# Loading the odd down rows once and splitting the raw gate and up buffer, in a Perceiver block with a mixture of experts

## The edit

The 64 odd down rows are loaded into the upper half of the raw tile alone. ScalarE copies them from there into both halves of the high part, in two instructions beside the one for the first 128 rows. The low part of these rows is made for the upper half alone, and the fifth matmul of a down block works on 64 rows, partitions 64 to 127. The raw gate and up buffer has the gate weights in its first half and the up weights in its second, where before the two alternated within each of the four chunks; the split tiles keep their form. The overflow block, which reads the raw buffers, follows: its group that holds the rest of gate and the first of up is done in two halves of 64 columns.

```diff
-        raw_gu = [flat(wT[n])[:, 0:2 * NC * FI].rearrange("p (c i) -> p c i", c=NC) for n in ("wq", "wk")]
+        raw_gu = [flat(wT[n])[:, 0:2 * NC * FI].rearrange("p (s c i) -> p s c i", s=2, c=NC) for n in ("wq", "wk")]
...
+        def gate_and_up(t):
+            return t[:, :, :].rearrange("p c (s i) -> p s c i", s=2)
...
             def load_gu(x, dst, q):
 
                 for s, w in ((0, Wg), (1, Wu)):
-                    sp.dma_start(dst[:, :, s * FI:(s + 1) * FI], w[bass.ds(x, 1)].rearrange("o (p c) i -> (o p) c i", c=NC)).then_inc(q, DMA)
+                    sp.dma_start(dst[:, s, :, :], w[bass.ds(x, 1)].rearrange("o (p c) i -> (o p) c i", c=NC)).then_inc(q, DMA)
 
             def load_d(x, dst, q):
                 w = Wd[bass.ds(x, 1)].rearrange("o i d -> (o i) d")
                 sp.dma_start(dst[:, 0, :], w[FI - P:FI, :]).then_inc(q, DMA)
-                for half in range(2):
-                    sp.dma_start(dst[half * F2:(half + 1) * F2, 1, :], w[0:F2, :]).then_inc(q, DMA)
+                sp.dma_start(dst[F2:P, 1, :], w[0:F2, :]).then_inc(q, DMA)
...
                 terms = [(a[pa][:, 0, tokens], w[pw][:, 0, :]) for pa, pw in PARTS]
-                terms += [(a[0][:, 1, tokens], w[part][:, 1, :]) for part in range(2)]
+                terms += [(a[0][:, 1, tokens], w[0][:, 1, :]), (a[0][F2:P, 1, tokens], w[1][F2:P, 1, :])]
                 terms += [(ac[pa][:, x.par, tokens], cw[pw][:, :]) for pa, pw in PARTS]
...
-                pe.wait_ge(sv["c_w_loaded"], (k + 1) * (8 * DMA))
+                pe.wait_ge(sv["c_w_loaded"], (k + 1) * (7 * DMA))
                 for j in range(3):
                     for s in range(1 if j == 1 else 2):
                         for c in range(NC):
-                            o = 2 * P if j else s * P
-                            lhsT = raw_gu[0][:, c, o:o + P] if j < 2 else raw_c[:, s, c, :]
-                            last = nc.tensor.matmul(g_bank[j][:, s * P:(s + 1) * P], lhsT, xn1T[:, c, :],
-                                                    start=(c == 0), stop=(c == NC - 1))
+                            dst, g, u = g_bank[j][:, s * P:(s + 1) * P], raw_gu[0][:, 0, c, :], raw_gu[0][:, 1, c, :]
+                            if j == 0 and s == 1:
+                                pieces = [(dst[0:F2, :], g[:, P:FI]), (dst[F2:P, :], u[:, 0:F2])]
+                            else:
+                                pieces = [(dst, (g[:, 0:P], u[:, F2:FI], raw_c[:, s, c, :])[j])]
+                            for rows, lhsT in pieces:
+                                last = nc.tensor.matmul(rows, lhsT, xn1T[:, c, :], start=(c == 0), stop=(c == NC - 1))
...
                 for j in range(3):
                     rhs = raw_d[0][:, j, :] if j < 2 else raw_cd
-                    last = nc.tensor.matmul(y_bank[0][:, :], act_a[:, j, 0:P], rhs, start=(j == 0), stop=(j == 2))
+                    rows = slice(F2, P) if j == 1 else slice(0, P)
+                    last = nc.tensor.matmul(y_bank[0][:, :], act_a[rows, j, 0:P], rhs[rows], start=(j == 0), stop=(j == 2))
...
             def gu_hi(x):
                 act.wait_ge(gu_loaded[x.par], (x.half + 1) * (2 * DMA))
-                last = copy(gu[x.par][0][:, :, :], raw_gu[x.par])
+                last = copy(gate_and_up(gu[x.par][0]), raw_gu[x.par])
...
             def d_hi(x):
-                act.wait_ge(d_loaded[x.par], (x.half + 1) * (3 * DMA))
+                act.wait_ge(d_loaded[x.par], (x.half + 1) * (2 * DMA))
                 act.wait_ge(sg["y0_full"], x.e - 1 + CREDIT)
                 act.wait_ge(sg["y1_full"], x.e - 1 + CREDIT)
-                last = copy(dn[x.par][0][:, :, :], raw_d[x.par])
+                hi, raw = dn[x.par][0], raw_d[x.par]
+                copy(hi[:, 0, :], raw[:, 0, :])
+                copy(hi[0:F2, 1, :], raw[F2:P, 1, :])
+                last = copy(hi[F2:P, 1, :], raw[F2:P, 1, :])
...
             def gu_lo(x):
                 dve.wait_ge(sg["whi_done"], x.e + 1 + CREDIT)
-                last = lo(gu[x.par], raw_gu[x.par], lambda t: t[:, :, :])
+                last = lo(gu[x.par], raw_gu[x.par], gate_and_up)
...
             def d_lo(x):
                 dve.wait_ge(sg["dhi_done"], x.e + 1 + CREDIT)
-                last = lo(dn[x.par], raw_d[x.par], lambda t: t[:, :, :])
+                lo(dn[x.par], raw_d[x.par][:, 0, :], lambda t: t[:, 0, :])
+                last = lo(dn[x.par], raw_d[x.par][F2:P, 1, :], lambda t: t[F2:P, 1, :])
```

## The program it belongs to

```python
def _moe(x2d, Wg, Wu, Wd, cw):
    g = jnp.einsum('th,ehi->eti', x2d, Wg)
    u = jnp.einsum('th,ehi->eti', x2d, Wu)
    a = jax.nn.silu(g) * u * cw.T[:, :, None]
    return jnp.einsum('eti,eih->th', a, Wd)

x = hidden_states.reshape(T, H)
w, sel = _routing(x, gate_w)                      # the best 4 of 32 experts for each token
rows = jnp.arange(T)[:, None]
cw_large = jnp.zeros((T, NUM_EXPERTS), x.dtype).at[rows, sel].add(w)
cw_small = jnp.zeros((T, NUM_CHUNK), x.dtype).at[rows, sel // GROUP].add(w)
large = _moe(x, Wg, Wu, Wd, cw_large)             # Wg, Wu: 32 x 512 x 192, Wd: 32 x 192 x 512
small = _moe(x, cWg, cWu, cWd, cw_small)          # cWg, cWu: 16 x 512 x 128, cWd: 16 x 128 x 512
return (large + SMALL_SCALE * small).reshape(B, S, H)
```

## Baseline

| | before |
|---|---|
| median of 3 runs | 629.35 us (628.06 to 631.97) |
| the profiled execution's own time | 628.32 us |
| its span in the trace | 626.3 us |
| TensorE matmul, busy | 557.9 us (89%) |
| TensorE weight load, busy | 480.2 us (77%) |
| VectorE busy | 409.5 us (65%) |
| ScalarE busy | 293.2 us (47%) |
| GpSimd busy | 253.1 us (40%) |
| granted TensorE clock, mean | 0.962 |
| DMA | 93.54 MB, mean 149 GB/s |
| DMA packets | 94960, of them 64381 under 2 KB |

### Profiler output for the unedited kernel

One profiled execution on the slowest core, in us unless ns is written; L12 is line 12 of the kernel. 1 busy time (PEld: TensorE's weight loads), 2 busy tenths in 40 slices (PEclk: granted clock), 3 DMA queues, 4 the chain that ended last, 5 costly groups with the idle time before them and its releaser, 6 DMA issues.

```text
span 626.3 us, 13892 instructions
## 1 busy us (share of the span) xinstructions
PE 557.9 (89%) x4734; PEld 480.2 (77%) x4735; DVE 409.5 (65%) x817; ACT 293.2 (47%) x487; POOL 253.1 (40%) x211
## 2 busy tenths in 40 slices
PE   3799999999999995139999999999999999999972
PEld 3485877868687673139999999999899899998961
DVE  2436566767676666756788658757887678875631
ACT  1333333323242321126768555747677676774510
POOL 5000012122121222451476566565765656656342
PEclk9899999999999999559999999999999999999987
DMA  9810321303111000655988998889888899778452
GB/s 247 228 59 19 104 82 41 120 2 119 53 66 52 2 35 35 185 147 148 237 213 229 203 260 218 211 176 266 221 206 218 196 258 250 203 214 195 104 123 27
DMA packets 94960, 93.54 MB, mean 149 GB/s; under 512 B 30589, under 2 KB 64381, under 8 KB 94928
## 3 DMA queue, kind: packets, MB, share of 16 engines
q1 hardware_dynamic: 81232, 76.26, 42.6%
q0 software_dynamic: 13696, 16.85, 14.0%
HBM read 85.66 MB, written 18.40 MB: 166 GB/s over the span
## 4 chain that ended last, share of the span: by engine, by line
PE 77%; DVE 5%; DMA 5%; issue 4%; ACT 4%; POOL 2%; SPq 1%; ACTq 0%; DVEq 0%; POOLq 0%
PE bank L948 12%; PE bank L910 11%; PE bank L743 9%; PE tpair L685 6%; PE bank L712 6%; PE bank L922 5%; PE pair L922 5%; PE pair L910 5%; PE bank L773 4%; PE bank L735 2%; DMA xn<-in_L_attn_w_k_dram 2%; PE pair L762 2%; PE bank L726 2%; PE tpair L884 2%; PE bank L792 1%
## 5 line engine op out<-in xcount | busy, mean ns | idle before, releaser
L610 POOL DMA_INDIRECT out_dram<-ctx_sb,back x64 | 124.7, 1949 | 111.3 <-DMA out_dram<-ctx_sb,back 56.5
L597 POOL DMA_INDIRECT ctx_sb<-xn_scratch,idx x64 | 72.3, 1130 | 34.2 <-issue 25.1
L520 POOL TENSOR_TENSOR rstd<-vare,neghalf 128x1 f32<-128x1 f32 x24 | 13.4, 560 | 161.3 <-DVE vare L1187 161.1
L910 PE MATMUL bank<-xT_hi,gu_hi 128*128 128x208 f32 x256 | 73.2, 286 | 4.4 <-DVE probs_buf L1443 4.4
L910 PE MATMUL bank<-xT_hi,gu_lo 128*128 128x208 f32 x256 | 70.8, 277 | 0.0
L910 PE MATMUL bank<-xT_lo,gu_hi 128*128 128x208 f32 x256 | 70.8, 276 | 0.0
L910 PEld LDWEIGHTS bank<-xT_hi,gu_hi 128*128 128x128 f32 x256 | 49.8, 194 | 5.4 <-DVE probs_buf L1443 4.3
L571 POOL DMA_INDIRECT list_scratch<-entry,slot x32 | 31.9, 998 | 48.5 <-issue 22.7
L910 PEld LDWEIGHTS bank<-xT_hi,gu_lo 128*128 128x128 f32 x256 | 49.8, 195 | 0.0
L910 PEld LDWEIGHTS bank<-xT_lo,gu_hi 128*128 128x128 f32 x256 | 49.8, 195 | 0.0
L884 PE MATMUL tpair<-ident,ctx_sb 128*128 128x128 f32 x128 | 27.7, 283 | 19.8 <-DMA ctx_sb<-xn_scratch,idx 19.8
(11 more groups left out here) (226 smaller groups left out, 1542.9 us busy)
## 6 DMA issues: line engine op xcount, KB each, us to landing
wvT<-in_L_ffn_Wd_dram SPq DMA_DIRECT2D x33, 256.0 KB
wvT<-in_L_ffn_Wd_dram SPq DMA_DIRECT2D x66, 128.0 KB
ctx_sb<-in_ctx_dram SPq DMA_DIRECT2D x8, 1024.0 KB, 5.2
wqT<-in_L_ffn_Wg_dram SPq DMA_DIRECT2D x17, 384.0 KB
wqT<-in_L_ffn_Wu_dram SPq DMA_DIRECT2D x17, 384.0 KB
wkT<-in_L_ffn_Wg_dram SPq DMA_DIRECT2D x16, 384.0 KB
wkT<-in_L_ffn_Wu_dram SPq DMA_DIRECT2D x16, 384.0 KB
woT<-in_L_ffn_cWg_dram SPq DMA_DIRECT2D x17, 256.0 KB, 4.9
```

What stands on the lines that cost most here:

```text
L597: return nc.gpsimd.indirect_dma_start(dst, None, xn_dram, bass.IndirectOffsetOnAxis(ap=at, axis=0), bounds_check=B * S - 1, oob_is_err=False)
L610: return nc.gpsimd.indirect_dma_start(of, bass.IndirectOffsetOnAxis(ap=at, axis=0), src, None, bounds_check=B * S - 1, oob_is_err=False, c ...
L910: last = nc.tensor.matmul(dst, lhsT(pw, c), xT[px][:, c, x.par, :], start=(c == 0 and n == 0), stop=(c == NC - 1 and n == 2))
```

## A guess before measuring

The prediction took TensorE to set the time in the expert loop, with the added ScalarE and VectorE work hidden. Its sum was 629.35 - 2 (ahead of the loop) + 1.3 (overflow block), about 628.7 us, range 622 to 637.

## Timing with the edit

The kernel now needs 3.6% more time.

The changed kernel takes 652.29 us (650.86 to 653.85) against 629.16 us before, a ratio of 1.036 with a 95% interval of 1.032 to 1.040: 23.1 us slower (medians of 4 runs each; the 629.35 us of the table were the median of the first three). The span of the profiled execution grew from 626.3 to 651.4 us.

A forecast was written before the change was run, and what follows sets the result against it.

The forecast's parts named there:

- The step that failed: Expert loop, down blocks: TensorE keeps its matmuls, one in eight with 64 rows instead of 128, in the same time.
- The rival: About 49 down blocks each expose a 190 ns weight load entering and leaving the 64-row matmul: 18.6 us, 648 us.
- all of slower together: Whole kernel: the chance given to a slower result was 0.19, beside 0.66 for within 1% and 0.15 for faster.
- The down copies of ScalarE: Expert loop: one copy of 1051 ns becomes three, 1842 ns, 0.8 us more an expert, 25 us over 32 experts.
- the low parts of VectorE: Expert loop: 1222 ns become two of about 685 ns, 0.15 us more an expert.
- the 1.6 us more a pair of experts: Expert loop: ScalarE's added copy time should vanish in its 4.2 us a pair of idle time for TensorE's pair matmuls.
- The freed DMA: Fewer down bytes and longer gate and up pieces free a resource TensorE does not wait for in the expert loop.
- The 1 to 3 us that were to come back ahead of the loop: Before the loop: fewer bytes may shorten the list scatter's 5.71 us DMA wait and a gather's 3.91 us.
- The overflow block: One group cut into 64-row halves: four matmuls more, eight records at 204 ns, 1 to 1.6 us more.

## Afterwards

### Why the prediction was wrong

The prediction forecast no change, 628.7 us, with a range of 622 to 637. The kernel took 652.29 us, 3.6% more than before.

- **Main cause: one matmul in eight of a down block went from 128 rows to 64.** A block of down (128 tokens of an expert) takes TensorE 0.40 us longer for going to 64 rows and back, and there are 49 such blocks. By the steps of the trace, the 46 blocks between the first and the last gate and up matmul account for 46 x 0.40 = 18.4 us, where this stretch, the expert loop, grew by 17.9 us (314.2 to 332.1). The kernel before with this one change took 646.02 us against 630.88, a ratio of 1.0239 (1.0194 to 1.0283), and its loop grew by 17.1 us. The changed kernel with all 128 rows back in that matmul took 636.33 us, and its loop 314.3 us. By these medians that matmul is worth 15 to 16 of the 23.1 us.
- **The step that failed: "TensorE keeps its matmuls, one in eight of a down block with 64 rows instead of 128; I expect the same time."** The count of instructions was right, but the sum put the change of rows at nothing, and in a loop where TensorE is busy 40.00 of 40.00 us the spacing of matmuls is the time. In rows of 128 the load of the next weights, 0.19 us, lies beside the running matmul, and matmuls follow each other every 0.23 us. The 64-row load does not start until 0.31 us after the matmul ahead of it, together with its own matmul, and the 128-row load that follows stands exposed in the same way: three steps take 0.31, 0.43 and 0.34 us, 1.08 in sum instead of 0.68. The Trainium skill, in TensorEngine Tiling (Array Packing), Key Properties, states that changing the tiling mode, not just the tile, drains TensorE. The trace agrees: in the run that put the two 64-row matmuls of an expert one behind the other, in the same half of the array, the 0.40 us came once for both, and with 96 rows in that matmul it did not come at all (634.11 us, the steps 0.23 us). That the array is emptied in between is the page's account; the runs show where the time is lost, not what happens in the array.
- **The rival was named and its price was right in sum, and it was given too little weight.** The strongest way to slower that the prediction named, an exposed weight load of 190 ns on entering the 64-row matmul and on leaving it, gave 18.6 us and 648 us; all of slower together had a chance of 0.19. The sum of the two, 0.38 us, is close to the measured 0.40, but the split is not: entering took 0.08 us more (0.31 for 0.23), leaving 0.20 and then 0.11 more. The trace of the kernel before already held changes of this kind, in its attention stages. Transposes of 128 rows follow each other there every 0.11 us, but the first 32-row matmul behind them, here with its load, began 0.20 us after the last, and the profile names no engine that held it:

```profile
43.98 0.25 PEld L762 LDWEIGHTS pair<-kT,qT 32*64 32x64 f32 x6 [0.17 <-issue]
```

- **ScalarE and VectorE: the sizes were right, the place only in part.** The down copies of ScalarE grew to 1857 ns an expert (1842 forecast) and the low parts of VectorE to 1377 ns (1370), and both vanished in idle time: with that work in place and 128 rows in the matmul, the loop was as long as before. But the 1.6 us more a pair of experts were to vanish in ScalarE's wait for the pair matmuls. That wait gave only 10.8 us over 16 pairs, 0.7 us a pair; 12.4 us came from ScalarE's wait for VectorE.
- **The freed DMA: right that the loop would not gain, wrong ahead of it.** 28 thousand fewer packets and a DMA share of 0.81 for 0.90 changed nothing in a loop that TensorE sets. The 1 to 3 us that were to come back ahead of the loop did not come: the write of the token lists to DRAM took 6.36 us for 5.71, and the gather of rows 4.91 for 3.91. The list write says nothing against the new loads, as it took 6.35 us with the old ones too, in the kernel before with 64 rows in the one matmul.
- **The overflow block: the sign was right, one size too large, and one term was left out.** The group that is cut into halves of 64 columns took 3.66 us for 3.27, 0.4 us more, not 1 to 1.6. The estimate gave each added record the mean of a full one. But at full clock, in the run with the 128 rows back in the loop, the 16 records of half width kept TensorE busy for 1.1 us together and the 8 of full width for 1.2, so the halving itself is nearly free. In the changed kernel the load ahead of the first half-width record and the one behind the last had 0.23 and 0.17 us of idle time that the profile puts down to no other engine, which points at the two changes of width. Left out was the down of this block, whose middle matmul also went to 64 rows: at full clock, in that same run, it took 3.25 us for 2.86.
- **What stays open.** Two runs took the 64-row form out of the down blocks and kept the rest of the change, with 128 rows at a ratio of 1.0126 (1.0059 to 1.0193) and with 96 rows at 1.0043 (1.0010 to 1.0077). They still lie some microseconds over the kernel before. Their loops are within 1 us of it, so the rest is outside the loop; it was not taken apart. In the profiled executions the load of the attention weights at the start, code that the change leaves alone, took from 13.80 to 16.57 us in five of the six kernels (in the sixth another load ends the wait there), and the gather ahead of the loop 3.91 and 3.94 us with the old loads, 4.91 and 4.99 with the new ones, 5.57 and 5.47 with the new ones and rows set to zero.

### What to carry to other kernels

Where TensorE sets the time, look at the rows of every matmul of a chain before cutting one to half the array: a single 64-row matmul among those with 128 cost 0.40 us here, more than the 0.23 us that one matmul takes. Keep the full rows and fill the unused ones with zeros that are written once (this brought the loop back to 314.3 us), or put the matmuls of the small form one behind the other, so that the change is paid once. Fewer bytes and packets were worth nothing in this loop, as no wait for them ended last there.

### What the runs showed of the hardware

- A change between 128 and 64 rows takes the overlap from both weight loads around it: the load begins together with its own matmul, 0.31 and 0.43 us behind the start of the matmul ahead, instead of beside that one. With 96 rows from partition 0 it does not. Two 64-row matmuls one behind the other pay once: 0.40 us for a pair of them in two down blocks, and 0.39 us in the down of the overflow block, whose 64-row matmul stands as two records in the trace.
- Matmuls on 64 columns of weights, two of them on different columns one behind the other, take together what one on 128 columns takes. In the overflow block of the run with the 128 rows back, at full clock (1.00 from 612.3 to 615.0 us), by shape:

```profile
L985 PE MATMUL bank<-xn1T,wqT 128*128 128x128 f32 x8 | 1.2, 287 | 1.8 <-DVE xn1T L1515 1.8
L985 PE MATMUL bank<-xn1T,wqT 128*64 128x128 f32 x16 | 1.1, 279 | 0.0
```

- The slow spell at the end of the program falls differently from kernel to kernel. The last two down blocks ran at a granted clock of 0.73 in the mean of 620.3 to 626.7 us after the change, between the two levels of 1.2 and 2.4 GHz, where the kernel before had 1.00 from 598 to 602 us and fell to 0.76 in the overflow block behind, from 605 to 612 us. TensorE had idled 1.65 us ahead of these blocks, against 1.07. With the full rows put back it idled 2.07 us there and ran the same blocks at 0.70, but the overflow block at 1.00; from the last gate and up to the end that kernel took 33.1 us, just as the one before, so there the spell only moved. In the changed kernel the overflow block was slow too: its down took 4.89 us at 0.74, where the run with the full rows back took 3.25 us at 1.00. What decides where the clock falls is not shown.
